# The layer 0 mixer's float32 products as sums of high and low fp32r parts

**Profiler page.** The page is one execution under the profiler, slowest core; times in us unless marked ns, Lnnn a source line. Parts: engine busy times, 40 slices in busy tenths (PEclk is TensorE's granted clock), DMA queues, the critical chain, the costliest instruction groups (busy, mean ns, idle before and its releaser), DMA issues.

```text
span 1768.3 us, 27041 instructions
## 1 busy us (share of the span) xinstructions
PE 1576.7 (89%) x9562; PEld 1140.3 (64%) x9562; DVE 1166.1 (66%) x1847; ACT 918.9 (52%) x1426; POOL 739.4 (42%) x664
## 2 busy tenths in 40 slices
PE   6679999999999549954999999999999999999976
PEld 4357767877877435632677777777777777777631
DVE  6747567567557156656766666777777777777647
ACT  2335545545545123311555556777776777676644
POOL 3406335334433255502323223556565555555410
PEclk9899999999999869975999999999999999999975
DMA  6715546445333268845233335767676667666464
GB/s 223 232 37 114 149 96 141 122 99 141 74 90 87 24 214 293 308 161 150 87 107 114 100 124 137 196 159 195 165 188 161 182 165 185 175 176 184 115 187 147
DMA packets 218918, 265.38 MB, mean 150 GB/s; under 512 B 19616, under 2 KB 160416, under 8 KB 218784
## 3 DMA queue, kind: packets, MB, share of 16 engines
q1 hardware_dynamic: 191904, 227.92, 42.6%
q0 software_dynamic: 26880, 35.73, 11.3%
HBM read 174.30 MB, written 88.75 MB: 149 GB/s over the span
## 4 chain that ended last, share of the span: by engine, by line
PE 39%; SPq 4%; DVE 3%; DMA 2%; ACT 1%; issue 1%; POOL 0%; DVEq 0%; ACTq 0%
PE a_hidden_bank L93 16%; PE a_bank L93 8%; PE a_bank L1522 5%; PE a_max_bank L1491 5%; PE a_score_bank L1512 3%; DMA a_ka<-qk 2%; SPq L1314 2%; SPq L1318 2%; PE a_max_bank L1537 1%; PE a_bank L1529 1%; DVE a_w20lo L1828 1%; ACT a_xThi L1670 1%; DVE a_neg_max L1787 1%; DVE a_hT1lo L1818 0%; SPq L1380 0%
## 5 line engine op out<-in xcount | busy, mean ns | idle before, releaser
L1648 ACT ACTIVATE a_prob<-a_score_bank 128x1024 f32<-128x1024 f32 x240 | 246.2, 1026 | 257.1 <-PE a_score_bank L1512 214.9
L1787 DVE TENSOR_REDUCE a_neg_max<-a_max_bank 128x2 f32<-128x1024 f32 x249 | 304.1, 1221 | 91.8 <-PE a_max_bank L1491 86.2
L1444 POOL DMA_INDIRECT fs<-a_y,a_token x80 | 127.1, 1589 | 189.2 <-ACT a_y L1696 164.9
L1491 PE MATMUL a_max_bank<-a_ka,a_qa 48*128 48x512 f32 x498 | 128.0, 511 | 23.4 <-DVE a_neg_max L1787 12.0
L1522 PE MATMUL a_bank<-a_prob,a_va 128*32 128x512 f32 x1024 | 147.2, 650 | 0.5 <-DVE a_ml L1796 0.5
L602 POOL DMA_INDIRECT f<-e_ye,c_slot_row x64 | 100.7, 1573 | 84.6 <-issue 64.6
L1810 DVE SCALAR_TENSOR_TENSOR a_tg<-a_tg,a_hidden_bank 128x512 f32<-128x512 f32 x112 | 76.7, 685 | 82.1 <-ACT a_tg L1658 82.1
L1512 PE MATMUL a_score_bank<-a_qa,a_ka 50*128 50x512 f32 x480 | 100.2, 413 | 5.1 <-DMA a_qa<-a_ml 2.7
L702 DVE TENSOR_TENSOR e_h<-e_bank,e_sge 128x512 f32<-128x512 f32 x64 | 44.3, 691 | 89.2 <-ACT e_sge L508 82.6
L358 PE MATMUL e_bank<-m_wqkv,x_rows 128*128 128x512 f32 (+1 forms) x256 | 91.3, 501 | 8.8 <-DVE e_qkv L642 8.8
L1491 PEld LDWEIGHTS a_max_bank<-a_ka,a_qa 48*128 48x128 f32 x498 | 47.9, 189 | 69.9 <-DVE a_neg_max L1787 23.3
(11 more groups left out here) (352 smaller groups left out, 4782.0 us busy)
## 6 DMA issues: line engine op xcount, KB each, us to landing
a_raw<-in_W SPq DMA_DIRECT2D x120, 512.0 KB
e_raw<-in_w SPq DMA_DIRECT2D x48, 512.0 KB, 3.8
a_qa<-qk SPq DMA_DIRECT2D x192, 64.0 KB
a_ka<-qk SPq DMA_DIRECT2D x192, 64.0 KB
xs<-c_pad SPq DMA_DIRECT2D x20, 516.0 KB
a_xg<-xs SPq DMA_DIRECT2D x20, 516.0 KB, 4.7
qk<-p_hi SPq DMA_DIRECT2D x32, 256.0 KB, 5.8
qk<-p_lo SPq DMA_DIRECT2D x32, 256.0 KB, 5.4
```

Source lines behind the costliest of these rows:

```text
L1444: nc.gpsimd.indirect_dma_start(f_rows, bass.IndirectOffsetOnAxis(token[x % 4][:, t:t + 1], 0), y[:, t, :], None, compute_op=ALU.add).then_ ...
L1491: nc.tensor.matmul(max_bank(g, m)[:, s, :], qa[q][rows, p, t * P:(t + 1) * P], ka[q][rows, p, :], start=True, stop=True).then_inc(p1_ps, 1)
L1648: nc.scalar.activation(prob[j % 2][:, 2 * p:2 * p + 2, :], score_bank(g, u)[:], ACT.Exp, scale=float(D) ** -0.5).then_inc(p_done, 1)
L1787: nc.vector.tensor_reduce(neg_max[:, g % 2, :, T * p + t], max_bank(g, m)[:], AX.X, ALU.max, negate=True).then_inc(mx_done, 1)
```

**Timings so far.**

| | before |
|---|---|
| time, median of 3 (lowest to highest) | 1772.76 us (1771.67 to 1774.93) |
| the profiled execution: time, span | 1770.29 us, 1768.3 us |
| PE, DVE, ACT, POOL busy over the span | 89%, 66%, 52%, 42% |
| first stage, then the choice, up to the first `up` | 0 to about 51 us, to 99.3 us |
| 160 to 560 us (experts and mixer): PE busy | 77 to 78 of each 80 us |

**Reference program.**

```python
xn = _layernorm(x, axis=-1)
s = _L0_attn_ref(xn, w_qkv, w_swiglu, w_out)        # the mixer
g = _silu(_L0_ffn_ref(xn, router_w1, router_w2, w1, w2, w3))
x = x + s * g

def _L0_attn_ref(x, w_qkv, w_swiglu, w_out):
    qkv = jnp.einsum('btd,ed->bte', rms_norm(x), w_qkv)
    q, k, v = jnp.split(qkv, 3, axis=-1)
    q = rms_norm(q)
    k = rms_norm(k)
    w = jnp.exp(k)
    kv = w * v
    w = jnp.cumsum(w, axis=1)
    kv = jnp.cumsum(kv, axis=1)
    y = jax.nn.sigmoid(q) * kv / (w + 1e-06)
    u, g = jnp.split(jnp.einsum('bte,fe->btf', y, w_swiglu), 2, axis=-1)
    return x + jnp.einsum('btd,ed->bte', u * jax.nn.silu(g), w_out)

def _L0_ffn_ref(h, router_w1, router_w2, w1, w2, w3):   # 16 experts, each takes its 64 best tokens of a batch
    router_logits = jax.nn.silu(h @ router_w1) @ router_w2
    probs = jax.nn.softmax(router_logits.transpose(0, 2, 1), axis=-1)
    weights, idx = jax.lax.top_k(probs, 64)
    weights = weights / (weights.sum(-1, keepdims=True) + 1e-09)
    # gather rows idx, silu(x w1) * (x w2) @ w3, times weights, add back at idx
```

**Modification.**

`qkv` becomes three fp32r products for each float32 one: the weights are split in the first stage, the normalised batch (`xq`) for each batch by ScalarE (high) and VectorE (low). The keys and values are split likewise (`high_kv`, `low_kv`); the running sums are products of the exact masks with both parts of every tile before, and POOL's partial sums go. ScalarE's exponentials move from `down` 0 of the odd experts to `up` 1, `high_kv` stands at `up` 2; VectorE's `keys_values` moves from `down` 0 to `up` 2, `low_kv` stands at `up` 3. The raw expert weights share two tiles instead of three, gathered rows one instead of two. The router's logits are one product a batch, collected in one bank, with no transposes after. POOL makes the factors of each batch at once, the zeroing of the experts' output moves into the second stage, and in layer 1 two loads and one copy change places. Cut to its core:

```diff
+    rw1, rw2 = sb("rw1", [P, DC, RH]), sb("rw2", [P, 2 * P - E0])
...
+            sp.wait_ge(half_set, 2)
+            sp.dma_start(rw2[:, P - E0:P], w["rw2"]).then_inc(r_in, 16)
+            load_x(2)
+            load_x(3)
             for n in range(NB):
-                if n + 2 < NB:
-                    load_x(n + 2)
+                if n + 4 < NB:
+                    load_x(n + 4)
                 sp.wait_ge(xn_done, n + 1)
                 sp.dma_start(at(xn_b, n), xn[n % 2][:]).then_inc(xn_out[n % 2], 16)
-            sp.dma_start(m.wout[:], w["wout"]).then_inc(m.w_in, 16)
-            for c in range(NB):
-                sp.dma_start(at(f_b, c), k.pad[:, :, 0:D]).then_inc(m.zeroed, 16)
...
+                first = (NB - 1 - n) * E0
+                nc.tensor.matmul(B[6][:], rw2[:, first:first + P], hT[:, n % 2, :], start=n == 0, stop=n == NB - 1).then_inc(lg_ps, 1)
...
+                if n == NB - 2:
+                    act.wait_ge(m.w_in, 2 * 16)
+                    nc.scalar.activation(m.wqkv[0][:], wqkv[:], ACT.Copy).then_inc(last_done, 1)
+            act.wait_ge(lg_ps, NB)
+            act.wait_ge(last_done, 2)
+            nc.scalar.activation(k.logits[:], B[6][:], ACT.Copy).then_inc(last_done, 1)
+            act.wait_ge(last_done, 3)
...
             for n in range(NB):
+                own = Steps(pool, r_done, 6, n)
+                now = slice(n * T, (n + 1) * T)
                 pool.wait_ge(veps_done, n + 1)
                 nc.gpsimd.tensor_tensor(rstd[:, n, :], veps[:, n, :], m.half[:, 0:T], ALU.pow).then_inc(rstd_done, 1)
-            own.step(nc.gpsimd.tensor_tensor(m.r2[:], small[:, 2, :], m.half[:], ALU.pow))
...
+                own.step(nc.gpsimd.tensor_tensor(m.r2[:, now], small[:, 2, now], m.half[:, now], ALU.pow))
+                own.wait()
+                own.step(nc.gpsimd.tensor_tensor(m.r2sq[:, now], m.r2[:, now], m.r2[:, now], ALU.mult))
+                own.step(nc.gpsimd.tensor_scalar(m.r2neg[:, now], m.r2[:, now], -1.0, None, ALU.mult))
...
+            dve.wait_ge(last_done, 1)
+            nc.vector.tensor_tensor(m.wqkv[1][:], wqkv[:], m.wqkv[0][:].bitcast(F32), ALU.subtract).then_inc(last_done, 1)
...
+    xq = [sb("xq" + part, [P, DC, S], F32R) for part in ("hi", "lo")]
+    qkv, den = sb("qkv", [P, T, 3 * D]), sb("den", [P, 2, D])
+    wkv = [sb("wkv" + part, [P, T, 2 * D], F32R) for part in ("hi", "lo")]
+    upper, ones = [sb(n, [P, P], F32R) for n in ("upper", "ones")]
...
+    guT = sb("guT", [P, DC, S])
+    y = guT[:].rearrange("p c (h d) -> p (c h) d", d=D)
+
+    ring = [sb(f"raw{i}", [P, DC * FF]) for i in range(2)]
+
+    def raw(i, e):
+        return ring[(3 * e + i + 1) % 2][:].rearrange("p (c f) -> p c f", c=DC if i < 2 else FC)
...
             def load(i, e):
-                if e:
-                    sp.wait_ge(w_lo, 3 * (e - 1) + i + 1)
-                elif i == 2:
+                j = 3 * e + i + 1
+                if j == 2:
                     sp.wait_ge(wsw_lo, 1)
-                sp.dma_start(raw[i][:], at((w1_d, w2_d, w3_d)[i], e)).then_inc(raw_in[i], 16)
-
-            sp.dma_start(wsw_raw, wsw_d).then_inc(raw_in[2], 16)
+                elif j > 2:
+                    sp.wait_ge(w_lo, j - 2)
+                sp.dma_start(raw(i, e), at((w1_d, w2_d, w3_d)[i], e)).then_inc(raw_in[j % 2], 16)
...
+            for c in range(NB):
+                sp.dma_start(at(f_b, c), k.pad[:, :, 0:D]).then_inc(m.zeroed, 16)
...
             def qkv_(n, t):
                 pe.wait_ge(qkv_sb, T * n + t)
+                pe.wait_ge(xq_lo, n + 1)
                 for bank, f0, f1 in ((QK, 0, 2 * D), (V, 2 * D, 3 * D)):
-                    for ch in range(DC):
-                        ins = nc.tensor.matmul(bank[:, 0:f1 - f0], m.xnT[:, n, ch, t * P:(t + 1) * P], m.wqkv[:, ch, f0:f1],
-                                               start=ch == 0, stop=ch == DC - 1)
+                    ins = product3(nc, bank[:, 0:f1 - f0], xq, m.wqkv, [((slice(None), ch, slice(t * P, (t + 1) * P)), (slice(None), ch, slice(f0, f1))) for ch in range(DC)])
                 ins.then_inc(qkv_ps, 1)
 
             def sum_(n, t):
-                pe.wait_ge(kv_done, T * n + t + 1)
+                pe.wait_ge(kv_lo, T * n + t + 1)
                 if t < 2:
                     pe.wait_ge(s0_done, n)
                 else:
                     pe.wait_ge(y_done, T * n + t - 1)
-                    pe.wait_ge(sums_done, 2 * n + t - 1)
-                ins = nc.tensor.matmul(MIX[t % 2][:], k.upper[:], wkv[:, t, :], start=True, stop=t == 0)
-                if t:
-                    before = wkv[:, 0, :] if t == 1 else sums[:, t - 2, :]
-                    ins = nc.tensor.matmul(MIX[t % 2][:], k.ones[:], before, start=False, stop=True)
+                parts = [(ones, j) for j in range(t)] + [(upper, t)]
+                pairs = [(mask, part[:, j, :]) for mask, j in parts for part in wkv]
+                for i, (mask, w) in enumerate(pairs):
+                    ins = nc.tensor.matmul(MIX[t % 2][:], mask[:], w, start=i == 0, stop=i == len(pairs) - 1)
                 ins.then_inc(cum_ps, 1)
...
             def exps(n):
                 act.wait_ge(scale_done, n + 1)
                 act.wait_ge(cum_ps, T * n)
-                act.wait_ge(sums_done, 2 * n)
                 act.wait_ge(y_done, T * n)
                 for t in range(T):
-                    nc.scalar.activation(wkv[:, t, 0:D], qkv[:, t, D:2 * D], ACT.Exp, scale=scale[:, t, 1:2]).then_inc(exp_done, 1)
+                    nc.scalar.activation(qkv[:, t, D:2 * D], qkv[:, t, D:2 * D], ACT.Exp, scale=scale[:, t, 1:2]).then_inc(exp_done, 1)
                 for t in range(T):
                     nc.scalar.activation(qkv[:, t, 0:D], qkv[:, t, 0:D], ACT.Exp, scale=scale[:, t, 0:1]).then_inc(exp_done, 1)
+
+            def high_kv(n):
+                for t in range(T):
+                    act.wait_ge(kv_done, T * n + t + 1)
+                    nc.scalar.activation(wkv[0][:, t, :], qkv[:, t, D:3 * D], ACT.Copy).then_inc(kv_hi, 1)
+
+            def high_xq(n):
+                act.wait_ge(qkv_ps, T * n)
+                nc.scalar.activation(xq[0][:], m.xnT[:, n], ACT.Copy).then_inc(xq_hi, 1)
...
             def gate(n, j):
                 act.wait_ge(uv_ps, DC * n + j + 1)
-                act.wait_ge(gu_done, DC * n + j)
-                nc.scalar.activation(sg[:], MIX[0][:], ACT.Silu).then_inc(sg_done, 1)
+                nc.scalar.activation(guT[:, j, :], MIX[0][:], ACT.Silu).then_inc(sg_done, 1)
...
                     expert_gate(a, i)
                     high_h(a, i)
+                    if i == 1 and a % 2 and a + 1 < E0:
+                        exps((a + 1) // 2)
+                    if i == 2 and a % 2 and a + 1 < E0:
+                        high_kv((a + 1) // 2)
                 elif kind == "down":
-                    if i == 0 and a % 2 and a + 1 < E0:
-                        exps((a + 1) // 2)
...
+                    if i == 1 and a % 2 and a + 3 < E0:
+                        high_xq((a + 3) // 2)
...
-            def partial(n):
-                pool.wait_ge(kv_done, T * (n + 1))
-                pool.wait_ge(cum_ps, T * n)
-                nc.gpsimd.tensor_tensor(sums[:, 0, :], wkv[:, 0, :], wkv[:, 1, :], ALU.add).then_inc(sums_done, 1)
-                pool.wait_ge(sums_done, 2 * n + 1)
-                nc.gpsimd.tensor_tensor(sums[:, 1, :], sums[:, 0, :], wkv[:, 2, :], ALU.add).then_inc(sums_done, 1)
...
             def keys_values(n):
-                dve.wait_ge(cum_ps, T * n)
-                dve.wait_ge(sums_done, 2 * n)
                 for t in range(T):
                     dve.wait_ge(exp_done, 2 * T * n + t + 1)
-                    nc.vector.scalar_tensor_tensor(wkv[:, t, D:], qkv[:, t, 2 * D:], m.r2[:, n * T + t:n * T + t + 1], wkv[:, t, 0:D],
+                    nc.vector.scalar_tensor_tensor(qkv[:, t, 2 * D:], qkv[:, t, 2 * D:], m.r2[:, n * T + t:n * T + t + 1], qkv[:, t, D:2 * D],
                                                    ALU.mult, ALU.mult).then_inc(kv_done, 1)
+
+            def low_kv(n):
+                dve.wait_ge(cum_ps, T * n)
+                for t in range(T):
+                    dve.wait_ge(kv_hi, T * n + t + 1)
+                    nc.vector.tensor_tensor(wkv[1][:, t, :], qkv[:, t, D:3 * D], wkv[0][:, t, :].bitcast(F32), ALU.subtract).then_inc(kv_lo, 1)
+
+            def low_xq(n):
+                dve.wait_ge(xq_hi, n + 3)
+                nc.vector.tensor_tensor(xq[1][:], m.xnT[:, n], xq[0][:].bitcast(F32), ALU.subtract).then_inc(xq_lo, 1)
...
             keys_values(0)
+            low_kv(0)
             for t in range(T):
                 divide(0, t)
...
                     low_h(a, i)
+                    if i == 2 and a % 2 and a + 1 < E0:
+                        keys_values((a + 1) // 2)
+                    if i == 3 and a % 2 and a + 1 < E0:
+                        low_kv((a + 1) // 2)
+                elif kind == "down" and i == 1:
```

(122 more changed lines are left out.)

22 lines of the change are left out of this document (8 added, 14 removed).

**Predicted.** PE was taken to set the pace from about 100 to 560 us, busy 77.70 of 80 us. Some 47 us lost against 20 gained gave 27 slower: 1773 + 27 + 3, about 1802 us, range 1768 to 1824.

**After the run.** Slower: a run takes 2.1% more time than it did.

The kernel after takes 1809.84 us (median of 4 runs, 1806.03 to 1811.18) against 1772.22 us before (1771.08 to 1774.93): a ratio of 1.0207, 95% interval 1.0186 to 1.0227 (here and below the ratio is estimated over all runs, so it is not quite the quotient of the medians). It is slower by about 38 us. That is clear of the noise; whether it reaches 2% is not, as the interval holds 1.02. The profiled execution took 1806.03 us, with a span of 1804.3 us, 36.0 us more than before.

The account below looks back on a forecast made before the run.

Parts of the forecast that it names:

- main step: In the mixer, exponentials moved to `up` 1 run ahead of the silu of `gates` 0, delaying `gates` 1; 27 us slower net.
- The wait for the gate: Before `gates` 1: exponentials and a second table load push the silu to near 211; PE stands about 4 us a batch.
- A second wait of 2 to 3 us before `out`: `high_kv` at `up` 2 waits for VectorE's keys and values and holds the second silu: another 2 to 3 us.
- the two waits: PE's waits before `gates` 1 and before `out`, over seven batches: some 47 us together.
- What the products save: fp32r `qkv` items and running sums in the mixer: 3.5 us of PE time a batch, 25 us over seven batches.
- What VectorE takes back: VectorE's divisions give back perhaps 5 of the 25 us that the fp32r products save over seven batches.
- The start and layer 1: Before the first expert, splitting keys and values adds about 3 us, POOL's factors some 3; layer 1's earlier load returns 2 or 3.

**Why the prediction was right, and where its steps were not.**

The forecast was slower, 1802 us (its terms add up to 1803) in a range of 1768 to 1824; 1809.84 was measured. Its main step held, and it is the main cause of the outcome: the exponentials moved from the second half of an expert, where no engine waited for ScalarE, to the stretch between the mixer's two gates, where the silu of the first gate stands behind them in ScalarE's list and the second gate's products need that silu. With the move alone in the kernel before it took 1816.54 us, 45 more; with the exponentials and the keys' and values' work behind them put back in the kernel after, it took 1777.40, 32 of the 38 us less. With a silu in place of the exponentials, and so without the two table loads, it took 1782.96, 27 us less.

- **The wait for the gate.** Forecast: a gate's silu near 211 instead of 205.83, and 4 us of waiting in each of seven batches. Measured: 3.98 us, seven times, 27.9 us. The sum of the rows of ScalarE before (a table load and the exponentials 4.6 us together, a second load 1.28) gave it to a tenth. The page of the Trainium skill "ScalarE: Activation LUTs", section "What ACT_TABLE_LOAD costs", counts about 1.28 us for a load and 1.38 for a drain with it. The trace agrees with the first (1.28); it shows no drain here, as the load at 213.39 starts 0.02 us after the activation before it ends (212.74 and 0.63), and the first exponential 0.01 us after the load.
- **A second wait of 2 to 3 us before `out`, from the high parts of the keys and values.** This step missed: no such wait is among those of the kernel after. In its place came a cost of nearly the same size that the forecast did not have; that the one nearly makes up for the other is luck. After the 4 us wait TensorE's clock was at 1.2 GHz, and the twelve products behind the wait took 4.36 to 5.26 us instead of 2.72, 14.3 us in seven batches. These slow products most likely hid the second wait: the high parts held the second silu back by only some 0.2 us, and with a silu in place of the exponential, where the clock stayed at 1.00, a wait of 1.2 us before `out` is there. So 47 us were forecast for the two waits, and 27.9 and 14.3, 42 us, are what the first wait and the clock cost.
- **What the products save.** Forecast: 0.5 us an item, 25 us in all, of which VectorE's divisions give back perhaps 5. A `qkv` item did take about the estimated 2.1 us (2.08 to 2.16). But TensorE's busy time over the seven batches fell by 3.6 us with the half clock in it, so without those 14.3 us by some 18: the term was some 7 us too large. One reason, as far as the trace tells, is that the 2.65 us of a float32 item were read where the next product also waited some 0.26 us for VectorE's `h`; the other three items of each batch took 2.39, and behind the first one after the change that wait is there still, 0.39 us. What VectorE takes back was mis-sized too: the waits for the experts' product grew by 14.6 us and those for its low part by 3.0, not by 5 in all, and the low part of the normalised batch, which the forecast had not put into that chain, is about half of the 14.6: with that part cut to 16 columns the wait was 6.8 us shorter and the kernel took 1797.32 us.
- **The start and layer 1.** Forecast: 6 us more before the first expert, 2 to 3 returned in layer 1. Measured: 3.1 us more at the mixer's first transposes, and 5.7 returned where TensorE's wait for the first queries and keys, now loaded ahead of the weights, fell from 7.19 to 1.47 us. The two errors, 3 us each, worked the same way: both terms made the forecast too high. A further 2.8 us returned later in layer 1; no run here says why.

The likeliest time was 8 us low, and that it came so near is in part luck. 20 us net were credited to the faster products, and nearly nothing is left of them, some 18 less 18. Against this stand errors of the other sign: 5 us less for the two waits than forecast, 3 less at the start and 6 more returned in layer 1.

**What to carry to other kernels.**

When several engines work through interleaved lists, the price of a piece of work is set by what stands behind it in its engine's list: here 5.9 us of ScalarE (two table loads and eight exponentials) cost nothing beside an expert's `down` and more than 6 us a batch ahead of a silu that TensorE waits for. Before moving work, put the times of the list one after another and look for the next instruction that the limiting engine needs; count a change of function table on both sides of it. A wait of the engine that sets the pace can cost more than its length, here half as much again (14.3 us behind 27.9), so look at the spacing of the products behind it too.

**What the runs showed of the hardware that was not expected.**

- After each wait of 3.98 us TensorE's products of 512 columns started 0.43 us apart and then 0.23 again; the count at the lower clock was not the same from wait to wait, 7 to 12 in the kernel after. With the exponentials and the keys' and values' work put back, five waits of 2.44 to 2.46 us differed: three were followed by 6 to 8 such products, two by none. With a silu in place of the exponential no wait from 160 to 560 us was longer than 1.75 us, and the clock stayed at 1.00 in every window. With float32 products elsewhere in the list (the move alone in the kernel before) the same wait had the same effect, 4.13 to 5.26 us for the twelve.
- An fp32r `qkv` item with 12 products holds TensorE for 2.08 to 2.16 us up to the next product, the float32 one with 8 instructions for 2.39 where no wait follows: three products for one were cheaper by 0.2 to 0.3 us so read, much less than what the place of the exponentials decided.
- Read up to the start of the next product, a float32 item looks cheaper than it is. Behind a running sum in float32 (its last pair at 225.58) the next product starts at 226.04, but its successor only at 226.67, 0.63 us later instead of 0.23; behind an fp32r sum the same two start at 240.42 and 240.65.
